# Reordered loads, selections and position tests in the front of an eight-core attention layer

### What does this kernel compute?

```python
# per batch row b (128 of them), x[b] is 32 channels x 512 positions, float32
def cond(x, session_ids, channel_counts, seq_lens, W_sess, b_sess, W2, b2):
    xm = x * cmask                                   # channels below the row's count
    h  = gelu(einsum('bct,bch->bht', xm, W_sess[session_ids]) + b_sess[session_ids])
    out = einsum('bht,hs->bst', h, W2) + b2
    return out * (arange(512) < seq_lens)            # the "position test"
def attn(x, w_attn, w_proj, adapter_wte, gating):    # 32 heads of 16, rotary, causal
    q, k, v = split(x @ w_attn.T)
    y = softmax(q k / 4, causal) v + gating * softmax(q ak / sqrt(512)) av   # ak, av: 10 prefix rows
    return y @ w_proj.T
x = x + attn(cond(x, ...), ...)
y = einsum('bsi,boi->bso', x, lora_weight[adapter_ids])    # one 512x512 table per batch row
x = x + ffn(y)      # quantise y, multiply by integer weights and scales, bias, round
```

### What was edited?

The session table is loaded from SyncE's queue ahead of the first tile, the constants' identity ahead of all query and key weights; the small session bias and b2 go out from ScalarE's queue, the prefix rows from GpSimd's after its selection. The warm matmuls at the start go from 12 to 8, and the four later ones go. Sessions of tiles 2 and 3 are chosen between the two halves of the first condition, into another bank. Only the first tile's position test stays in VectorE's front, and the others come later. The zeroing of the value buffer on ScalarE is split in two. In the steady part, tables 12 and 13 are fetched before GpSimd spreads the last tile's keys, and for the last tile the copy of the turned prefix weights stands between the two exponentials. GpSimd's splits of the value weights wait for the last low part of the query and key weights.

```diff
--- before.py
+++ after.py
@@ -32,7 +32,7 @@
 VW = HD + 1
 MAGIC = 12582912.0
 MASKED = -1.0e30
-WARM, WARM_ON, WARM_FIRST = 12, 3, 2
+WARM, WARM_FIRST = 8, 2
 
 
 _layout, _at = {}, 0
@@ -95,7 +95,7 @@
         B_Q, B_K, B_V, B_S, B_MIX, B_Y, B_Z = 0, 1, 2, 3, 5, 6, 7
         B_H, B_A, B_AT = (B_S, B_S, B_S, B_Q), (B_Z, B_Z, B_Z, B_MIX), (B_Y, B_Y, B_Z, B_Z)
         FIRST_H, FIRST_A, FIRST_T = (B_S, B_Q), (B_Z, B_MIX), (B_Y, B_S + 1)
-        B_W, B_BIAS, B_AK, B_AV, B_TURNED = (B_Z, B_V, B_MIX, B_MIX), B_Y, B_MIX, B_V, B_Z
+        B_W, B_BIAS, B_AK, B_AV, B_TURNED = (B_Z, B_V, B_S, B_S), B_Y, B_MIX, B_V, B_Z
 
         def place(name, at, shape, dt=F32):
             return nc.alloc_sbuf_tensor_at("s_" + name, shape, dt, offset=at)
@@ -184,7 +184,7 @@
         paT = sb("paT", [HPC * AD, KC, P])
         assert at <= 224 * KB, at
 
-        names = ("rows_ready places_ready lens_ready inside_placed onehot_ready selected rest_selected w_chosen w_placed warm_ready v_zeroed ones_placed hbias_done hbias_ready "
+        names = ("rows_ready places_ready lens_ready inside_first inside_placed onehot_ready selected rest_selected w_chosen w_placed warm_ready v_zeroed ones_placed hbias_done hbias_ready "
                  "h_first gelu_first a_first a_out_first a_turned_first at_high_first at_low_first "
                  "h_done gelu_done a_done a_out a_turned at_high at_low qk_high_first qk_high qk_low v_high v_split "
                  "wp_high wp_low wf_scaled wf_high wf_low adapter_done prefix_kept prefix_turned keys_ready values_turned values_ready consts_ready scales_ready "
@@ -268,10 +268,10 @@
                 sp.dma_start(wq_raw[:, c, 2 * CH:3 * CH], w_qkv[chunk(c), 2 * CH:3 * CH]).then_inc(wv_in[c], 16)
 
             sp.dma_start(ints[:, :], ints_d).then_inc(ints_in, 16)
+            sp.dma_start(wsess[:, :, :], w_sess.rearrange("(k s) c h -> (s c) k h", k=2)).then_inc(sess_in, 16)
             load_x(0)
-            load_qk(0)
             sp.dma_start(cst[:, FIRST:MID], cst_d[:, FIRST:MID]).then_inc(ident_in, 16)
-            for c in range(1, KC):
+            for c in range(KC):
                 load_qk(c)
             sp.dma_start(cst[:, MID:CST], cst_d[:, MID:CST]).then_inc(cst_in, 16)
             load_x(1)
@@ -334,7 +334,7 @@
             def hidden(t):
 
                 pe.wait_ge(x_in[t], 16)
-                pe.wait_ge(S["w_placed"], 2 if t == 1 else 3)
+                pe.wait_ge(S["w_placed"], 3)
                 if t == 1:
                     pe.wait_ge(S["at_low_first"], 2)
                 if t == 2:
@@ -637,23 +637,18 @@
             pe.transpose(ps[:, B_V, 0:1], b2row[:, :], const("blk4", 1)[:, 0:1])
             done(pe, "selected", 1)
             choose(1).then_inc(S["w_chosen"], 1)
-            for n in range(WARM_ON):
-                pe.matmul(ps[:, B_Y, :], warm[:, 0:P], warm[:, :], start=True, stop=True)
             condition_first(0)
+            done(pe, "rest_selected", 0)
+            choose(2)
             condition_first(1)
-            pe.matmul(ps[:, B_Y, :], warm[:, 0:P], warm[:, :], start=True, stop=True)
+            choose(3).then_inc(S["w_chosen"], 1)
             turn_first(0)
             turn_first(1)
-            queries_keys_first([(0, 0), (1, 0), (0, 2), (1, 2)])
-            pe.wait_ge(S["a_out_first"], 2)
-            done(pe, "rest_selected", 0)
-            choose(2)
-            choose(3).then_inc(S["w_chosen"], 1)
-            queries_keys_first([(2, 0), (2, 2), (3, 0), (3, 2), (0, 1), (1, 1), (2, 1), (3, 1)]).then_inc(S["qk_done"], 1)
+            queries_keys_first([(0, 0), (1, 0), (0, 2), (1, 2), (2, 0), (2, 2), (3, 0), (3, 2), (0, 1), (1, 1), (2, 1), (3, 1)]).then_inc(S["qk_done"], 1)
             hidden(1)
             prefix(1)
+            hidden(2)
             prefix(2)
-            hidden(2)
             condition(1)
             turn(0)
             turn_a(1)
@@ -715,14 +710,18 @@
         @block.scalar
         def _(act):
             act.dma_start(cst[:, 0:FIRST], cst_d[:, 0:FIRST]).then_inc(first_in, 16)
-            act.dma_start(wsess[:, :, :], w_sess.rearrange("(k s) c h -> (s c) k h", k=2)).then_inc(sess_in, 16)
+            act.dma_start(bs8[:, :, :], b_sess).then_inc(bias_in, 16)
             for a in range(2):
                 act.dma_start(w2c[HID * a:HID * (a + 1), :], w2).then_inc(w2_in, 16)
+            act.dma_start(b2row.rearrange("a (b s) -> a b s", b=BPT), b2.rearrange("(a b s) -> a b s", a=1, b=1).to_broadcast([1, BPT, TOK])).then_inc(b2_in, 16)
             act.wait_ge(S["warm_ready"], 1)
             act.activation(spare[:, 0:1], warm[:, 0:1], ACT.Gelu)
             act.wait_ge(first_in, 16)
-            act.activation(vbd.rearrange("p h b d -> p (h b d)"), const("tok").broadcast_to([P, HEADS * BPT * VW]), ACT.Copy, scale=0.0).then_inc(S["v_zeroed"], 1)
-            act.dma_start(ad[:, :, :], ad_t.rearrange("(c p) a -> p c a", p=P)).then_inc(ad_in, 16)
+
+            def clear_values(k):
+                heads = slice(HEADS // 2 * k, HEADS // 2 * (k + 1))
+                act.activation(vbd[:, heads, :, :].rearrange("p h b d -> p (h b d)"), const("tok").broadcast_to([P, HEADS // 2 * BPT * VW]), ACT.Copy,
+                               scale=0.0).then_inc(S["v_zeroed"], 1)
 
             def activate_first(k):
                 act.wait_ge(S["h_first"], k + 1)
@@ -830,19 +829,21 @@
                     so_far(act, "z_done", t, k)
                     act.activation(o[t % 2][:, columns(t, k)], ps[:, Z[k], columns(t, k)], ACT.Copy, bias=MAGIC).then_inc(S["rounded"], 1)
 
+            clear_values(0)
             activate_first(0)
             activate_first(1)
+            clear_values(1)
             at_high_first(0)
             at_high_first(1)
             qk_high(2)
             qk_high(3)
             masks()
             v_high(0)
+            activate(1)
             v_high(1)
-            activate(1)
             v_high(2)
+            activate(2)
             v_high(3)
-            activate(2)
             keep_k(0)
             keep_q(0)
             spread_keys(0)
@@ -883,8 +884,8 @@
             keep_x(TILES - 2)
             prefix_weights(TILES - 1)
             weights(TILES - 1, 0)
+            keep_prefix_weights(TILES - 1)
             weights(TILES - 1, 1)
-            keep_prefix_weights(TILES - 1)
             q_high(TILES - 2)
             y_high(TILES - 1)
             keep_x(TILES - 1)
@@ -941,17 +942,22 @@
                     dve.tensor_copy(b2col[:, :], ps[:, B_V, 0:1])
                 dve.tensor_copy(wsel[:, a:b, :].rearrange("p t h -> p (t h)"), ps[:, B_W[a], HID * a:HID * b]).then_inc(S["w_placed"], 1)
 
+            def inside_first():
+                dve.wait_ge(S["places_ready"], 1)
+                done(dve, "lens_ready", 0)
+                dve.tensor_scalar(inside[0][:, :], inside[TILES - 1][:, :], own_len[:, 0:1], None, ALU.is_lt).then_inc(S["inside_first"], 1)
+
             def inside_of(t):
-                dve.wait_ge(S["places_ready"], 1)
                 if t == TILES - 1:
-                    done(dve, "inside_placed", t - 1)
+                    dve.wait_ge(S["inside_first"], 1)
+                    dve.wait_ge(S["inside_placed"], TILES - 2)
                 dve.tensor_scalar(inside[t][:, :], inside[TILES - 1][:, :], own_len[:, t:t + 1], None, ALU.is_lt).then_inc(S["inside_placed"], 1)
 
             def rows():
                 dve.tensor_scalar(lora_rows[:, :], ints[:, AID], float(P), const("part"), ALU.mult, ALU.add).then_inc(S["rows_ready"], 1)
 
             def place_ones():
-                dve.wait_ge(S["v_zeroed"], 1)
+                dve.wait_ge(S["v_zeroed"], 2)
                 dve.tensor_copy(vbd[:, :, :, HD], const("blk4").unsqueeze(1).broadcast_to([P, HEADS, BPT])).then_inc(S["ones_placed"], 1)
 
             def qk_high_first(c):
@@ -964,7 +970,7 @@
 
             def a_out_first(k):
                 dve.wait_ge(S["a_first"], k + 1)
-                done(dve, "inside_placed", 0)
+                dve.wait_ge(S["inside_first"], 1)
                 done(dve, "w_placed", 1)
                 dve.scalar_tensor_tensor(am[0][:, half_of(k)], ps[:, FIRST_A[k], 0:CH // 2], b2col[:, 0:1], inside[0][:, half_of(k)], ALU.add,
                                          ALU.mult).then_inc(S["a_out_first"], 1)
@@ -980,7 +986,7 @@
                 if t == 3:
                     done(dve, "a_turned", 0)
                 done(dve, "a_done", t - 1)
-                done(dve, "inside_placed", t)
+                done(dve, "inside_placed", t - 1)
                 dve.scalar_tensor_tensor(am[t % 2][:, :], ps[:, B_A[t], :], b2col[:, 0:1], inside[t][:, :], ALU.add, ALU.mult).then_inc(S["a_out"], 1)
 
             def at_low(t):
@@ -1137,11 +1143,10 @@
 
             setup()
             done(dve, "lens_ready", 0)
-            for t in range(TILES):
-                inside_of(t)
-            qk_high_first(0)
+            inside_first()
             place_sessions(1, 1, 2)
             a_out_first(0)
```

(15 more changed lines are left out.)

### What does the profiler show before the change?

The page is one execution under the profiler, slowest core; times in us unless marked ns, Lnnn a source line. Parts: engine busy times, 40 slices in busy tenths (PEclk is TensorE's granted clock), DMA queues, the critical chain, the costliest instruction groups (busy, mean ns, idle before and its releaser), DMA issues.

```text
span 131.8 us, 3119 instructions; the slowest of 8 cores (128.5 to 131.8 us)
## 1 busy us (share of the span) xinstructions
PE 123.8 (94%) x1319; PEld 88.0 (67%) x1320; DVE 86.8 (66%) x157; ACT 57.4 (44%) x96; POOL 42.3 (32%) x40
## 2 busy tenths in 40 slices
PE   6997999999999989999999999999999976899990
PEld 2463875454886886884689878648988413797690
DVE  1369969979817943998999279784473882531461
ACT  1942846797680187115329804101681350302131
POOL 6300035807934770000389600247374200000000
PEclk9999999999999999999999999999999999999999
DMA  2888988674999069500008999603999999910004
GB/s 79 214 241 249 336 272 279 223 279 90 318 249 298 32 179 256 209 0 5 0 10 259 286 276 293 239 0 65 298 293 286 308 377 300 328 65 5 0 0 159
DMA packets 8141, 25.22 MB, mean 191 GB/s; under 512 B 2360, under 2 KB 2880, under 8 KB 6080
## 3 DMA queue, kind: packets, MB, share of 16 engines
q0 software_dynamic: 2368, 16.78, 43.0%
q1 hardware_dynamic: 4656, 8.13, 19.0%
q10 hardware_dynamic: 1104, 0.12, 0.7%
HBM read 23.98 MB, written 1.05 MB: 190 GB/s over the span
## 4 chain that ended last, share of the span: by engine, by line
PE 88%; DVE 4%; ACT 3%; issue 2%; DVEq 0%; ACTq 0%
PE ps L373 25%; PE ps L532 9%; PE ps L569 8%; PE ps L590 4%; PE ps L625 4%; PE ps L555 4%; PE ps L468 3%; PE ps L479 3%; PE ps L500 3%; PE ps L346 2%; PE ps L618 2%; PE ps L512 2%; PE ps L601 2%; PE ps L359 2%; PE ps L450 2%
## 5 line engine op out<-in xcount | busy, mean ns | idle before, releaser
L373 PE MATMUL ps<-s_wq_hi,s_ath 128*128 128x512 f32 x48 | 18.8, 408 | 0.1
L373 PE MATMUL ps<-s_wq_hi,s_atl 128*128 128x512 f32 x48 | 18.0, 392 | 0.0
L373 PE MATMUL ps<-s_wq_lo,s_ath 128*128 128x512 f32 x48 | 17.6, 391 | 0.0
L1244 POOL DMA_INDIRECT s_lora<-in_w_lora,s_lora_rows x12 | 13.1, 1091 | 7.1 <-PE ps L468 4.2
L1224 POOL TENSOR_TENSOR s_pa<-s_pa,s_sma 128x320 f32<-128x320 f32 x4 | 3.0, 747 | 27.6 <-DVE s_sma L1079 27.6
L373 PEld LDWEIGHTS ps<-s_wq_hi,s_ath 128*128 128x128 f32 x48 | 8.9, 188 | 2.7 <-issue 0.8
L1235 POOL TENSOR_TENSOR s_wq_lo<-s_wq_raw,s_wq_hi 128x512 fp32r<-128x512 f32 x4 | 5.7, 1430 | 14.8 <-ACT s_wq_hi L743 14.8
L373 PEld LDWEIGHTS ps<-s_wq_hi,s_atl 128*128 128x128 f32 x48 | 9.0, 188 | 2.0
L769 ACT ACTIVATE s_vbd<-ps 32x512 f32<-32x512 f32 x16 | 9.7, 606 | 1.3 <-PE ps L373 1.2
L373 PEld LDWEIGHTS ps<-s_wq_lo,s_ath 128*128 128x128 f32 x48 | 9.0, 188 | 1.7
L812 ACT ACTIVATE s_work<-ps 128x512 f32<-128x512 f32 (+1 forms) x5 | 2.6, 513 | 15.0 <-PE ps L544 15.0
(11 more groups left out here) (178 smaller groups left out, 279.3 us busy)
## 6 DMA issues: line engine op xcount, KB each, us to landing
s_wq_raw<-in_w_qkv SPq DMA_DIRECT2D x4, 512.0 KB, 9.0
s_x<-in_x SPq DMA_DIRECT2D x4, 256.0 KB, 10.4
s_wq_raw<-in_w_qkv SPq DMA_DIRECT2D x4, 256.0 KB, 10.5
s_wp_raw<-in_w_proj SPq DMA_DIRECT2D x1, 1024.0 KB, 13.4
s_wf_raw<-in_w_ffn SPq DMA_DIRECT2D x1, 1024.0 KB, 11.2
out_rows<-s_o_even SPq DMA_DIRECT2D x2, 256.0 KB, 4.8
s_ws<-in_w_scale SPq DMA_DIRECT2D x1, 256.0 KB, 9.7
s_bi<-in_bias SPq DMA_DIRECT2D x1, 256.0 KB, 9.2
```

The source lines that it names most:

```text
L373: return pe.matmul(ps[:, third, :], (ath, atl)[a][:, t, c, :], wq[b][:, c, third * CH:(third + 1) * CH], start=first, stop=last_one)
L1244: pool.indirect_dma_start(table(n), None, lora_src, bass.IndirectOffsetOnAxis(ap=lora_rows[:, n:n + 1].bitcast(U32), axis=0)).then_inc(arr ...
```

### How fast was the old version?

| what | before |
|---|---|
| time, median of 3 runs | 134.73 us (133.06 to 136.11) |
| profiled execution's own time | 133.6 us |
| its span, slowest core | 131.8 us |
| spans of the 8 cores | 128.5 to 131.8 us |
| TensorE matmul busy | 123.8 us (94%) |
| VectorE / ScalarE / GpSimd busy | 86.8 / 57.4 / 42.3 us |
| granted clock, all cores | 0.996 to 1.0 |
| read from memory | 23.98 MB |

### What did the forecast say?

The prediction took the chain of waits from 12.13 us on as almost wholly TensorE's, so an earlier tensor start pays; 0.8 us front, 0.3 tail and 0.2 earlier landings sum to 1.3 us, giving 133.4 us, range 131.0 to 135.2.

### Faster or slower?

Change in run time: +3.6%.

| what | before | after |
|---|---|---|
| median | 134.18 us (133.06 to 136.11, 4 runs) | 138.19 us (137.07 to 138.77, 4 runs) |
| ratio to before, 95% interval | | 1.0361 [1.0187, 1.0535] |
| span of the slowest core in the profile | 131.8 us | 136.8 us |
| spans of the 8 cores, mean | 128.5 to 131.8, 130.3 us | 130.8 to 136.8, 133.7 us |
| mean granted clock of the cores | 0.996 to 1.0 | 0.957 to 0.999 |

The changed kernel is slower by 3.6% (3.0% by the medians).

What follows compares the result with a forecast made beforehand.

Steps and rivals of the forecast that it cites:

- 0.2 from earlier landings: Last term of the sum: loads landing earlier give 0.2 us, beside 0.8 for the front and 0.3 for the tail.
- The rival it named: Front: fewer warm matmuls leave TensorE idle at the lower clock; products lose about 3 us, 137.5 us; slower by over 2%: 0.05.
- The chance of 0.05 for slower: Whole kernel: chance 0.05 of slower by over 2%, against 0.78 within 2% and 0.17 faster by over 2%.
- The front's gain of 0.8 us: Front, up to the end of the first products: they end near 18.9 us instead of 19.72, giving 0.8 us.
- a forecast of 11.5: Front: with the earlier masked output and session table, the products start near 11.5 us instead of 13.04.
- the third and fourth block of weights: Front: the fourth query and key block, awaited at 14.67 us, has its cast end near 15.7 and holds the products.
- idle time: Front, TensorE: the sessions' 0.84 us of choosing only moves into idle time.
- The tail's 0.3 us: Tail: 0.3 us in the sum; moving the prefix weights' copy is worth 0.4 us at most where TensorE would wait.
- The 1.80 us gap: Tail: an issue gap of 1.80 us hides the copy's move; early table fetches may shorten it, a little on average.

### Why was the prediction wrong?

The measured median was 138.19 us, ratio 1.0361; the prediction said 133.4, with 131.0 to 135.2 as its range.

**The main cause.** The change moved the small loads of the session bias and of b2, the 0.5 KB bias row of the condition's output, from the head of GpSimd's queue to ScalarE's. b2 was then issued fifth there, at 3.0 us instead of 2.0, and was there at 8.7 to 10.9 us instead of 7.8 to 8.4 on the eight cores. TensorE waited 0.3 to 3.1 us for it on all eight cores, where before one had waited 0.2 us. On the five cores that waited longest the clock dropped to half behind that idle stretch, and the first products ended at 22.1 instead of 19.4 us in the mean.

With these two loads alone put back, and all else of the change kept, the kernel took 131.84 to 136.19 us in ten runs, all of them under the quickest run of the changed kernel, 137.07 us. Its median was 134.9 us, beside 133.53 before on that chip; by ratio it is 0.9916 [0.9833, 0.9998] of before, which rests on the three quickest runs. With b2 alone moved up to second in ScalarE's queue, no core waited for it, but all waited 0.3 to 4.0 us for w2, the condition's output weights, now last there, and the ratio was 1.0244. With the two loads alone moved in the kernel before, it was 1.0321 [1.0186, 1.0457], again by another load: the bias held up the session table, which landed at 7.6 to 9.2 us instead of 4.9 to 6.7. So it is the two more small loads in that queue that cost the time; which wait they cause depends on what then stands late.

**The step that failed** is the term "0.2 from earlier landings". The prediction added it for the moved loads as a gain, priced the one that moved forward (the session table) and never asked what b2 would do, which moved back by 1.0 us of issue. It is not a size but a missing term with the other sign. Against the kernel with those loads back, means over the cores split it: the choice behind b2 comes 2.44 us later (9.84 less 7.40), the way from there to the first product takes 1.49 us more at the slow clock (5.30 less 3.81), and 0.85 us come back because the weights have landed by then (6.96 less 7.81): 3.1 us in all. That b2 is late is shown. That the slow clock follows from the idle stretch rests on its place behind it, on five cores that waited 2.1 us or more and fell, and on one that waited only 0.7 us and kept the fast clock.

**The rival it named** was TensorE at the lower clock, for 137.5 us, with the fewer warm matmuls (products of dummy data that only keep TensorE busy; 8 at the start instead of 12, and four later ones gone) as the reason. The size was near, and the reason is a second part of the loss, not the main one. With the warm matmuls alone put back the mean span of the eight cores fell from 133.7 to 131.6 us in the profiled runs, and cores that waited up to 1.75 us for b2 kept the fast clock. Yet one core waited 2.72 us and fell to half clock all the same, and the median was still 137.75 us. With them alone taken away from the kernel before, the ratio was 1.0105 [0.9993, 1.0217], which is not clear of no change, but two of its four runs took over 138 us and their median was 136.75. They matter on cores where TensorE has not yet risen when it has to wait: cores 2 and 4 of the changed kernel waited only 0.3 and 0.5 us for b2 and still ran their front at 1.2 GHz. With the two loads put back, five of the ten runs took 134.99 to 136.19 us; with the warm matmuls put back as well, none of ten took more than 134.83, at a median of 133.94 us. That, too, points to the warm matmuls, though it is not shown where those five runs lost their time. The chance of 0.05 for slower was too low for a front in which most loads had moved.

**The front's gain of 0.8 us** was right in kind and about twice too large. With the two loads back, the first product comes at 11.21 instead of 12.82 us, against a forecast of 11.5, and the first products end at 19.02 instead of 19.42: 0.4 us. As forecast, the third and fourth block of weights held them (waits of 0.79 and 0.87 us on one core). The two choices of sessions that moved ahead of them did not fall into idle time, as the prediction had it, but into a stretch in which TensorE has no gap, 7.35 to 11.16 us on that core less 0.24; the later waits for weights absorb them.

**What it did not see behind them:** the new order of the next tiles' hidden layers and prefix products. From the end of the first products to the first scores the five kernels with this order take 8.6 to 9.0 us in the mean, the three with the old order 8.0. TensorE now waits 0.5 us there for the Gelu of the second tile, which the prefix value products used to cover. That eats the 0.4 us of the front and more: with the two loads put back, the first scores start at 27.64 us, 0.3 later than before. The order was not undone by itself, and what made that kernel's three quickest runs quicker than before stays open.

**The tail's 0.3 us** did not appear. From the first scores to the end of the span the eight cores need 102.9 us in the mean before and 103.0 after. The copy of the prefix weights did move between the exponentials. The early fetch of the two tables was not run alone; three cores of the changed kernel waited 0.6 to 1.2 us for earlier tables, and two of the kernel before 0.3 and 1.0. For the last four tables one core waited 0.3 us before and none after, which is the only sign of a gain. The 1.80 us gap that the prediction hoped to shorten is gone on the slowest core after, without a shorter way to the end.

### What carries over to other kernels?

In this kernel a small load that opens the chain was priced by when its queue got to issue it and by what was issued ahead of it, not by its bytes. For every load that a change touches, write down issue and landing before and after, also for those that are pushed back by the one in favour, and compare with the first instruction that needs them. A wait in the front is paid twice if TensorE drops to half clock behind it, and warm matmuls soften that but do not replace the load: with all of them back, cores kept the fast clock through waits of up to 1.75 us and one fell behind 2.72; with only 8 at the start, two cores had not even risen. In an eight-core kernel look at every core: here one waited 0.3 us for the same load for which another waited 3.1.

### What did the runs show of the hardware?

A small load that was issued a little later landed much later. The timelines have these issues, and the waits or the times to landing give the other end. The last column says whether the first block of query and key weights (512 KB, SyncE's queue) was already issued, at 1.66 us in the kernel before and at 2.64 in the changed one.

| load, kernel | issued | landed, eight cores | weights ahead |
|---|---|---|---|
| session table on ScalarE's queue, before | 1.2 us | 4.9 to 6.7 us | no |
| the same, 0.7 us later (bias ahead of it) | 1.9 us | 7.6 to 9.2 us | yes |
| b2 on GpSimd's queue, before | 2.0 us | 7.8 to 8.4 us | yes |
| b2 on GpSimd's queue, changed kernel with it back | 2.0 us | 5.9 to 7.0 us | no |
| b2 on ScalarE's queue, changed kernel | 3.0 us | 8.7 to 10.9 us | yes |
| w2, second copy, on ScalarE's queue behind b2 and bias | from 3.2 us | 10.8 to 12.0 us | yes |

The Trainium skill ("DMA: Bandwidth & Descriptors", section "Issuing engines are not separate DMA queues") says that DMAs of all issuing engines run on the same 16 DMA engines and interleave, and that issuing from several saves only the sequencer's time. The rows fit the first: from the same queue at the same moment b2 needed 5.8 to 6.4 us with the weights ahead of it and 3.9 to 5.0 without. They also show that the time saved can be what counts: 0.7 us of issue became 3.6 us of landing on the slowest cores (9.2 against 5.6). Each row is from one profiled run, the sizes differ (the table 64 KB, b2 0.5 KB), and no run moved the weights alone, so that they are the reason is not shown. Whether GpSimd's queue fares better for itself was not tried.

The granted clock read 1.00 on two cores whose matmuls were spaced for 1.2 GHz up to near 17 and 20 us (1.06 us for two matmuls of 512 columns, against 0.59 where the clock had risen). So where the column reads 1.00 from the start, the spacing of the matmuls has to be compared before it is believed.
